# Masks added by whole-array products, and two expert tiles' activations written straight to SBUF

## The edit

The mask is added by two products of 128 rows for each destination (heads group 0 and 1), both from mask_add, where there were four products of 64x64, two of them from the copy with swapped halves. The swapped copy, its 16 transfers and the waits on them go. In the expert part ScalarE writes the activations of the shared tile (tile 11 of 13) and of the last tile (tile 12) straight to the SBUF buffers `hid`, and VectorE's copy and product for these eight tiles go. For that, the last tile has a slot of its own, set to one once by GpSimd, and the routing rows are transferred into its rows 64 to 71; the other tiles share three slots instead of two. A PSUM bank of such a tile is free after the gate (s_z). VectorE makes the low halves of the last three tiles, not of two; ScalarE's activation of tile 50 comes ahead of the copy of tile 51; and five of VectorE's routing steps move behind the first half of the next row maximum and qk cut. The diff, cut:

```diff
-HID_SLOTS = 2
+HID_SLOTS = 3
-LATE_TILES = 2
+LATE_TILES = 3
...
+        def is_weighed(n):
+            return 0 <= n and n % TILES < SHARED_TILE
+        def hid_of(n):
+            return hid[:, HID_SLOTS if n % TILES == TILES - 1 else n % HID_SLOTS]
+        def hid_ready(eng, n):
+            if is_weighed(n):
+                eng.wait_ge(s_hid, routed(n) + 1)
+            elif n >= 0:
+                eng.wait_ge(s_act, n + 1)
+        def z1_free(eng, n):
+            if is_weighed(n):
+                eng.wait_ge(s_hid, routed(n) + 1)
+            elif n >= 0:
+                eng.wait_ge(s_z, n + 1)
...
-            def swap_mask(k):
-                sp.wait_ge(s_mask, k + 1)
-                for a in (0, 64):
-                    sp.dma_start(mask_swap[a:a + 64, k % MASK_RING], mask_add[64 - a:128 - a, k % MASK_RING])\
-                        .then_inc(s_swap[k % MASK_RING], 16)
...
             def fill_last_rows(c):
-                need(sp, s_hid, TILES * c)
-                sp.dma_start(last_rows[BIAS_ROW:BIAS_ROW + E, :], routing[:, c * CHUNK:(c + 1) * CHUNK])\
+                sp.wait_ge(s_rest, 1)
+                need(sp, s_hid_lo, TILES * c)
+                sp.dma_start(hid_of(TILES - 1)[BIAS_ROW:BIAS_ROW + E], routing[:, c * CHUNK:(c + 1) * CHUNK])\
                     .then_inc(s_last_rows, 16)
...
-                    pool.memset(last_rows[:], 1.0).then_inc(s_ones, 1)
-                    pool.memset(act_last[:], 0.0).then_inc(s_rest, 1)
...
+            pool.wait_ge(s_v, PAIRS)
+            pool.memset(hid_of(TILES - 1), 1.0).then_inc(s_rest, 1)
             for n in range(ALL_TILES - LATE_TILES):
...
             def silu(n):
                 act_e.wait_ge(s_z, n + 1)
+                k = REST if n % TILES == TILES - 1 else P
+                if is_weighed(n):
+                    o = z1_bank[n % Z_RING]
+                else:
+                    if k == P:
+                        act_e.wait_ge(s_hid_lo, n - HID_SLOTS + 1)
+                    else:
+                        act_e.wait_ge(s_rest, 1)
+                        need(act_e, s_hid_lo, n - TILES + 1)
+                    o = hid_of(n)
+                act_e.activation(o[0:k], z[0:k, n % Z_RING], ACT.Silu).then_inc(s_act, 1)
             def cut_hi(n):
+                hid_ready(act_e, n)
                 if n % TILES == TILES - 1:
-                    need(act_e, s_hid, n - TILES + 1)
-                k = REST if n % TILES == TILES - 1 else P
-                act_e.activation(act_of(n)[0:k], z[0:k, n % Z_RING], ACT.Silu).then_inc(s_act, 1)
-            def cut_hi(n):
-                act_e.wait_ge(s_hid, n + 1)
+                    act_e.wait_ge(s_last_rows, 16 * (n // TILES) + 16)
...
             for n in range(ALL_TILES + 2):
                 behind_attention(n)
-                if 2 <= n < ALL_TILES:
+                if 2 <= n < ALL_TILES - 1:
                     copy_z3(n)
                 if 1 <= n <= ALL_TILES:
                     silu(n - 1)
+                if n == ALL_TILES - 1:
+                    copy_z3(n)
...
                 if j == 6:
-                    route(0, 13, 22)
+                    route(0, 13, 17)
...
                 if j == 5:
                     route(0, 2, 7)
+                if j == 6:
+                    route(0, 18, 22)
...
             def weigh(n):
-                c, m = tile_of(n)
                 dve.wait_ge(s_act, n + 1)
-                if m < SHARED_TILE:
-                    dve.wait_ge(s_rows[routed(n) % WEIGHT_RING], 16 * row_dmas(n))
-                if m == TILES - 1:
-                    dve.wait_ge(s_last_rows, 16 * c + 16)
-                need(dve, s_hid_lo, min(n - HID_SLOTS + 1, ALL_TILES - LATE_TILES))
-                k = n % HID_SLOTS
-                if m == SHARED_TILE:
-                    dve.tensor_copy(hid[:, k], act_of(n)).then_inc(s_hid, 1)
-                else:
-                    rows_m = weight_rows[:, routed(n) % WEIGHT_RING] if m < SHARED_TILE else last_rows[:]
-                    dve.scalar_tensor_tensor(hid[:, k], act_of(n), ecols_sb[:, 2, m:m + 1], rows_m,
-                                             ALU.add, ALU.mult).then_inc(s_hid, 1)
+                dve.wait_ge(s_rows[routed(n) % WEIGHT_RING], 16 * row_dmas(n))
+                need(dve, s_hid_lo, n - HID_SLOTS + 1)
+                m = n % TILES
+                dve.scalar_tensor_tensor(hid_of(n), z1_bank[n % Z_RING], ecols_sb[:, 2, m:m + 1],
+                                         weight_rows[:, routed(n) % WEIGHT_RING], ALU.add, ALU.mult).then_inc(s_hid, 1)
...
-                if n:
+                if is_weighed(n - 1):
                     weigh(n - 1)
...
             def add_mask(o, b, way):
-                for g, held in ((0, mask_add), (1, mask_swap)):
-                    for a in (0, 64):
-                        to = (a + 64 * g) % P
-                        m = held[a:a + 64, b // 2 % MASK_RING, b % 2, way * P:(way + 1) * P]
-                        pe.matmul(o[to:to + 64, g, :].rearrange("p (n k) -> p n k", n=G),
-                                  ident_bf[a:a + 64, a:a + 64],
-                                  m.rearrange("p (n k) -> p n k", n=1).broadcast_to([64, G, P]),
-                                  start=True, stop=False, skip_group_check=True)
+                m = mask_add[:, b // 2 % MASK_RING, b % 2, way * P:(way + 1) * P]
+                for g in range(2):
+                    pe.matmul(o[:, g, :].rearrange("p (n k) -> p n k", n=G), ident_bf[:],
+                              m.rearrange("p (n k) -> p n k", n=1).broadcast_to([P, G, P]),
+                              start=True, stop=False, skip_group_check=True)
...
             def layer1(n):
                 if m == TILES - 1:
-                    pe.wait_ge(s_hid, n - Z_RING + 1)
+                    z1_free(pe, n - Z_RING)
...
```

More of the change, by code:

```diff
@@ L102, in build @@
         mask_add = sb("mask_add", [P, MASK_RING, 2, 2 * P], BF16)
-        mask_swap = sb("mask_swap", [P, MASK_RING, 2, 2 * P], BF16)
         stack = sb("stack", [P, STACK_RING, 2, GROUP, 2 * P], BF16)
@@ L148, in build @@
         weight_rows = sb("weight_rows", [P, WEIGHT_RING, CHUNK])
-        last_rows = sb("last_rows", [P, CHUNK])
         z3 = stack[:, 0].rearrange("p w i t -> p (w i t)").bitcast(F32).rearrange("p (k t) -> p k t", t=CHUNK)
@@ L154, in build @@
         hid = xin[:].rearrange("p k i c -> p k (i c)")
-        act_last = sb("act_last", [P, CHUNK])
         hid_hi = sb("hid_hi", [P, HID_RING, CHUNK], F32R)
@@ L171, in build @@
         s_bo = sem("s_bo")
-        s_ones = sem("s_ones")
         s_rest = sem("s_rest")
@@ L186, in build @@
         s_mask = sem("s_mask")
-        s_swap = sems("s_swap", MASK_RING)
         s_xn_t = sem("s_xn_t")
@@ L293, in stored @@
             return 16 * (k // 2 + 1) + (16 if k % 2 == 0 else 0)
-        def act_of(n):
-            return act_last[:] if n % TILES == TILES - 1 else z1_bank[n % Z_RING]
+        def is_weighed(n):
[12 more added lines that the diff above has]
+                eng.wait_ge(s_z, n + 1)
         def qk_of(k, w):
@@ L414, in _ @@
                     store_parts(j + 3)
-                if pair_exists(j + 3):
-                    swap_mask(j + 3)
                 if 3 <= j + 5 < PAIRS:
@@ L427, in fill_rows @@
                     c_old, m_old = divmod(r - WEIGHT_RING, SHARED_TILE)
-                    sp.wait_ge(s_hid, TILES * c_old + m_old + 1)
+                    sp.wait_ge(s_hid, SHARED_TILE * c_old + m_old + 1)
                 c, m = tile_of(n)
@@ L443, in store_result @@
                              x1[:, 4 * c:4 * c + 4, :]).then_inc(s_out, 16)
-            sp.wait_ge(s_ones, 1)
             for c in range(CHUNKS):
@@ L570, in cut_hidden @@
                 need(pool, s_layer2, n - HID_RING + 1)
-                pool.tensor_tensor(hid_lo[:, n % HID_RING], hid[:, n % HID_SLOTS], hid_hi[:, n % HID_RING],
+                pool.tensor_tensor(hid_lo[:, n % HID_RING], hid_of(n), hid_hi[:, n % HID_RING],
                                    ALU.subtract).then_inc(s_hid_lo, 1)
@@ L745, in _, with cut_hi @@
             act_e.wait_ge(s_const, N_CONST)
-            act_e.wait_ge(s_rest, 1)
             def silu(n):
                 act_e.wait_ge(s_z, n + 1)
-                if n % TILES == TILES - 1:
-                    need(act_e, s_hid, n - TILES + 1)
-                k = REST if n % TILES == TILES - 1 else P
-                act_e.activation(act_of(n)[0:k], z[0:k, n % Z_RING], ACT.Silu).then_inc(s_act, 1)
-            def cut_hi(n):
-                act_e.wait_ge(s_hid, n + 1)
+                k = REST if n % TILES == TILES - 1 else P
[9 more added lines that the diff above has]
+                act_e.activation(o[0:k], z[0:k, n % Z_RING], ACT.Silu).then_inc(s_act, 1)
+            def cut_hi(n):
+                hid_ready(act_e, n)
+                if n % TILES == TILES - 1:
+                    act_e.wait_ge(s_last_rows, 16 * (n // TILES) + 16)
```

(28 more changed lines are left out.)

## The program it belongs to

```python
def xattn(query, key_in, value, mask, ...):           # 16 heads of 8
    q, k, v = (_split_heads(t @ w.T + b) for ...)
    scores = jnp.einsum('bhqd,bhkd->bhqk', q, k) / jnp.sqrt(8.0)
    scores = jnp.where(mask == 0, -1e9, scores)       # mask: int32, 16 x 128 x 128
    attn = jax.nn.softmax(scores, axis=-1)
    return merge_heads(jnp.einsum('bhqk,bhkd->bhqd', attn, v)) @ w_out.T + b_out
def ffn(x, ...):                                      # 8 experts of 176, 2 chosen, and a shared one
    scores = jax.nn.softmax(xf @ gate_w.T, axis=-1)
    _, idx = lax.top_k(scores + gate_b, 2)
    rw = zeros((T, 8)).at[arange(T)[:, None], idx].add(take_along_axis(scores, idx, -1))
    h = silu((einsum('td,edh->teh', xf, w1) + b1) * (einsum('td,edh->teh', xf, w3) + b3))
    y = einsum('te,ted->td', rw, einsum('teh,ehd->ted', h, w2) + b2)
    return y + (silu((xf @ sw1 + sb1) * (xf @ sw3 + sb3)) @ sw2 + sb2)
x = x + tanh(g_xattn) * xattn(_layernorm(x), ctx, ctx, mask)
x = x + tanh(g_ffn) * ffn(_layernorm(x))
```

## Where the time went without the edit

| | before |
|---|---|
| median of 3 runs | 248.19 us (247.43 to 249.02) |
| profiled execution: time / span | 247.83 us / 246.0 us |
| granted TensorE clock, mean | 0.991 of full |
| PE busy | 214.7 us (87%), 2042 products |
| DVE busy | 176.9 us (72%) |
| ACT busy | 166.7 us (68%) |
| POOL busy | 157.0 us (64%) |
| mask products (L1105) | 256, of 64x64 by 512 columns |
| DMA moved | 30.97 MB, 28709 packets |

### Its profile

How to read it: one execution, slowest core, us unless ns; L and a number is a source line. 1 busy time by engine, 2 the same in 40 slices (tenths; PEclk the granted TensorE clock), 3 DMA queues, 4 the chain that set the end, 5 groups by cost and what they waited for, 6 DMA issues and landing times.

```text
span 246.0 us, 5830 instructions
## 1 busy us (share of the span) xinstructions
PE 214.7 (87%) x2042; PEld 152.1 (62%) x2043; DVE 176.9 (72%) x389; ACT 166.7 (68%) x320; POOL 157.0 (64%) x209
## 2 busy tenths in 40 slices
PE   1596678895899999879999999898999999999973
PEld 0243245563676756546676788666778888888841
DVE  3755676979589788884599848799757666767662
ACT  2211255674677775749798779996888978987871
POOL 6769463867698675738539785555557666766640
PEclk9998899999999999999999999999999999999999
DMA  6536776968556544220935342042372654165101
GB/s 207 177 114 200 211 210 156 264 183 216 142 144 174 168 126 130 64 54 7 136 77 135 114 104 88 23 110 93 136 155 54 138 157 133 43 136 160 52 0 44
DMA packets 28709, 30.97 MB, mean 126 GB/s; under 512 B 4392, under 2 KB 21032, under 8 KB 28680
## 3 DMA queue, kind: packets, MB, share of 16 engines
q1 hardware_dynamic: 26896, 29.60, 44.8%
q10 hardware_dynamic: 760, 0.79, 1.1%
q0 software_dynamic: 1024, 0.21, 0.5%
HBM read 25.07 MB, written 4.26 MB: 119 GB/s over the span
## 4 chain that ended last, share of the span: by engine, by line
PE 24%; POOL 24%; issue 20%; DVE 11%; DMA 11%; ACT 4%; ACTq 2%; SPq 1%; POOLq 1%; DVEq 0%
POOL hid_lo L571 22%; DMA stack<-max_t 4%; DVE neg_max L844 4%; PE bank L1165 3%; DMA parts_scratch<-qk_parts 3%; PE score_banks L1129 3%; PE score_banks L1105 3%; DMA stack<-parts_scratch 2%; PE prob_banks L1105 2%; ACTq L324 2%; DMA xin<-xc 2%; PE prob_banks L1142 2%; SPq L375 1%; DVE qk_rest L823 1%; PE bank L1089 1%
## 5 line engine op out<-in xcount | busy, mean ns | idle before, releaser
L571 POOL TENSOR_TENSOR hid_lo<-xin,hid_hi 128x512 fp32r<-128x512 f32 x50 | 66.0, 1321 | 39.4 <-ACT hid_hi L758 38.3
L844 DVE TENSOR_REDUCE neg_max<-score_banks 128x8 f32<-128x1024 f32 x32 | 39.0, 1220 | 18.3 <-PE score_banks L1129 18.2
L624 ACT ACTIVATE probs<-prob_banks 128x1024 f32<-128x1024 f32 x32 | 32.5, 1015 | 13.4 <-PE prob_banks L1142 13.4
L512 POOL DMA_DIRECT2D stack<-max_t x32 | 19.6, 614 | 23.1 <-ACT max_t L617 23.0
L758 ACT ACTIVATE hid_hi<-xin 128x512 fp32r<-128x512 f32 x52 | 32.5, 625 | 1.5 <-DVE xin L1023 1.2
L1335 PE MATMUL bank<-hid_lo,we_hi 128*128 128x512 f32 x52 | 20.8, 401 | 1.2 <-POOL hid_lo L571 0.6
L1329 PE MATMUL bank<-hid_hi,we_hi 128*128 128x512 f32 x52 | 21.4, 411 | 0.3 <-ACT hid_hi L758 0.3
L950 DVE SCALAR_TENSOR_TENSOR stack<-score_banks,ecols_sb,stack 128x512 f32<-128x512 f32 (+1 forms) x18 | 13.4, 747 | 10.0 <-PE score_banks L1251 6.7
L1330 PE MATMUL bank<-hid_hi,we_lo 128*128 128x512 f32 x52 | 20.5, 395 | 0.0
L950 DVE SCALAR_TENSOR_TENSOR stack<-prob_banks,ecols_sb,stack 128x512 f32<-128x512 f32 (+1 forms) x17 | 12.7, 747 | 8.6 <-PE prob_banks L1251 6.2
L1105 PE MATMUL score_banks<-mask_add,ident_bf 64*64 64x512 bf16 x64 | 13.1, 404 | 5.7 <-DVE neg_max L844 5.6
(11 more groups left out here) (171 smaller groups left out, 615.2 us busy)
## 6 DMA issues: line engine op xcount, KB each, us to landing
weight_rows<-routing_scratch SPq DMA_DIRECT2D x16, 256.0 KB, 3.4
parts_scratch<-qk_parts SPq DMA_DIRECT2D x7, 384.0 KB, 3.8
stack<-parts_scratch SPq DMA_DIRECT2D x14, 192.0 KB
we_in<-experts SPq DMA_DIRECT2D x7, 312.0 KB, 4.8
xin<-xc SPq DMA_DIRECT2D x8, 256.0 KB, 4.4
mask_in<-mk SPq DMA_DIRECT2D x8, 256.0 KB, 3.1
stack<-parts_scratch SPq DMA_DIRECT2D x14, 128.0 KB
weight_rows<-routing_scratch SPq DMA_DIRECT2D x8, 224.0 KB, 3.3
```

The costliest lines, as they stand in the source:

```text
L571: pool.tensor_tensor(hid_lo[:, n % HID_RING], hid[:, n % HID_SLOTS], hid_hi[:, n % HID_RING], ALU.subtract).then_inc(s_hid_lo, 1)
L624: act_e.activation(probs[:, n % PROB_RING], prob_banks[:, :, :], ACT.Exp, scale=QSCALE)\
L844: dve.tensor_reduce(neg_max[:, b % 2, :, 0, G * h:G * h + G], score_banks[:, :, :].rearrange("p g (h k) -> p g h k", h=G), AX.X, ALU.max, ...
```

## Forecast, written ahead of the run

The prediction took TensorE to bound the kernel in attention and experts. It summed 248.2 us + 8.5 lost to the masks - 2.7 back from experts, tail and transfers = 254.0 us, range 249.8 to 259.0.

## Measured

Change in run time: +1.3%.

| | before | after |
|---|---|---|
| median (range, runs) | 247.90 us (244.78 to 250.24, 20) | 250.05 us (248.86 to 252.60, 20) |
| ratio | | 1.0128 (95%: 1.0092 to 1.0163), that is 3.2 us (2.3 to 4.0) |
| profiled execution: time / span | 247.83 / 246.0 us | 251.95 / 250.1 us |
| PE busy | 214.7 us (87%) | 225.1 us (90%) |

A forecast was written before the change was run, and what follows sets the result against it.

The forecast's parts named there:

- Step 1: Attention masks: two whole-array products in sequence cost 0.21 us more on score_banks, 0.13 to 0.21 on prob_banks, 11 to 13.5 in all.
- Step 2: Attention: TensorE's idle time and early waits for transfers absorb part of the masks' added work; 8.5 us counted as lost.
- Step 3: Late attention: the removed transfers, about 1 MB of 31, were on no long wait; 0.5 us back at most.
- Step 4: Experts: shorter TensorE bank waits around chunks' last tiles, some 1 us; last weighing off the tail's chain, about 1.2 us.
- Step 5: VectorE's moved routing steps, late in attention: the prediction gave them no term, pricing them at nothing.
- the forecast 2.7: Experts, tail and removed transfers together: 2.7 us come back.

## Review

### Why the direction was right and the loss smaller than forecast

**The main cause.** The kernel is 3.2 us slower (2.3 to 4.0) because a mask that took one pass of TensorE now takes two. The four 64x64 products of before filled four different quadrants and ran side by side, 0.24 us for all; two products of the whole array follow one another, 0.43 us. With this part alone the kernel was 6.8 us slower (4.4 to 9.3; by the plain medians 3.6), and with four 64x64 products arranged so that only two fit side by side it was 6.2 us slower (4.8 to 7.7), each mask taking what two whole-array products take. The rest of the change, alone, made it 2.5 us faster (1.3 to 3.8). As the whole came to 3.2 us, the masks' share, with whatever the removed transfers gave back, is about 5.7 us.

The Trainium skill, "TensorEngine Tiling (Array Packing)", section "Tiling Modes", says that tiles of the array work independently and can run in parallel, with four tiles of 64x64. The traces agree: four products within 0.24 us when they take four tiles, 0.46 us when they take two.

**Step 1, the work added to TensorE: right.** The prediction had 0.21 us more on one mask of a quarter (the step of eight heads of one batch, 32 of them in attention) and 0.13 to 0.21 on the other, 11 to 13.5 us in all. Measured from starts: 0.19 and 0.21 us, 12.8 us in all.

**Step 2, how much of it is lost: mis-sized, and this is the step that failed.** The prediction took 8.5 us of it as lost, and about 5.7 us were. (Run times alone do not settle this: with the two-pass masks and the transfers kept the kernel was 7.2 us slower, with an interval from 4.9 to 9.5. The stages below do, behind row maximum 15.) Its own terms do not give 8.5 either: it named 0.19 us of idle time a quarter, 6 us in 32, and early waits for transfers on top, but took only 2.5 to 5 us off its 11 to 13.5. VectorE takes one row maximum in each quarter; numbered 0 to 31, their starts mark the stages in the profiled executions. From row maximum 15 to 28 attention took 3.45 us longer (35.76 to 39.21), 0.27 us a quarter out of 0.40, and that is the very rate of 8.5 us in 32 quarters. So the prediction had the late rate right and applied it to the early quarters too, where no cost shows. From row maximum 6 to 14 the kernel before took 22.86 us, the one with the masks alone 22.82, and the one with these masks and the transfers kept 22.96; the spread of this stage is wider than that (22.04 us in another kernel with one-pass masks, 24.22 in the whole change), so a cost of some tenths is not ruled out. There TensorE had waited for transfers into the stack. Waits of TensorE from 30 to 66 us, before:

```profile
PE prob_banks L1142 <- DMA stack<-max_t: 4.7, 3, 3.1
...
PE score_banks L1129 <- DMA stack<-parts_scratch: 0.6, 1, 0.6
```

With the masks alone it waited for no transfer there, with the whole change 1.3 us, and with everything but the masks changed 3.2 us: the added passes ran in the time of these waits. The 3.1 us in that first row is one late transfer of 6.94 us; it is why the stage from maximum 14 to 15 took 5.64 us in that execution, and not something that the change removed: it was 3.61 us in another kernel with the same masks and transfers, and 3.00 us in the one with two-pass masks and the transfers kept.

**Not foreseen: a VectorE instruction that the new timing runs into.** In all five kernels with two-pass masks a routing instruction of 32 elements a row, which takes 0.19 us otherwise, took 2.1 to 2.7 us, and the row maximum behind it (number 29) came 4.4 us after the one ahead of it, not 3.3 (5.0 with the transfers kept). Kernel with the masks alone, VectorE and then GpSimd:

```profile
103.88 2.10 DVE L913 SCALAR_TENSOR_TENSOR r_bias<-r_sel,r_bias 128x32 f32<-128x32 f32 x1
```

```profile
103.09 1.22 POOL L502 DMA_DIRECT2D stack<-max_t  x2 [1.45 <-ACT max_t L607]
104.33 1.52 POOL L495 TENSOR_TENSOR we_lo<-we_in,we_hi 128x624 fp32r<-128x624 f32 x1
```

It ends 0.13 us after GpSimd's subtraction (with the transfers kept it took 2.69 us and ended 0.06 us after the next subtraction too). In the three kernels with one-pass masks it was over before that subtraction began. The kernel before, VectorE and then GpSimd:

```profile
102.13 0.19 DVE L924 SCALAR_TENSOR_TENSOR r_bias<-r_sel,r_bias 128x32 f32<-128x32 f32 x1
```

```profile
101.65 1.22 POOL L512 DMA_DIRECT2D stack<-max_t  x2 [1.12 <-ACT max_t L617]
102.88 1.52 POOL L505 TENSOR_TENSOR we_lo<-we_in,we_hi 128x624 fp32r<-128x624 f32 x1
```

Here it took 0.19 us in the midst of the same transfer issues, so the issues alone do not hold it. Of the 1.1 us in that quarter about 0.27 is what two-pass masks cost in every late quarter; the other 0.8 is a collision that the later timing brings, not TensorE's work. No run took it away by itself, and it is a reading of traces. The Trainium skill, "SBUF — State Buffer", section "SBUF: two separate sides", says that VectorE and GpSimd share one pair of ports, held for a whole instruction while the other blocks, also for a VectorE instruction with two SBUF inputs against a GpSimd one that reads SBUF. The trace agrees in the end, close to the subtraction's; the VectorE instruction is shown as started 0.45 us ahead of the subtraction, and what held it in that time stays open.

**Step 3, the transfers of the swapped copy: 0.5 us back at most. Within what was measured.** With them kept beside the new masks the kernel was 0.8 us slower, with them removed from the old masks (in a kernel that adds the mask with its row halves exchanged to half of the heads) 0.7 us faster, and neither can be told from nothing. At the start something may be lost: without the wait on them filler products ran early, TensorE idled 2.50 instead of 1.43 us before the first scores, and in that execution its clock was at 1.2 GHz from 22 to 26 us and longer. With twelve filler products for seven it was up there, fell later, and the kernel was no faster (ratio 1.0141 to the kernel before, 1.0128 without the added filler).

**Step 4, the experts: 1 us in bank waits, wrong; the tail 1.2 us, right.** The forecast was that TensorE would wait less for banks around each chunk's last tiles, and that the last weighing would leave the chain. ScalarE makes one high half for each of the 52 tiles; from high half 0 to 48 all eight kernels, before, after and the six variants, took 107.50 to 107.53 us. TensorE is full there, and eight fewer VectorE instructions, a third slot and earlier free banks did not move one tile. The tail gave 1.57 us (11.93 to 10.36 us from high half 48 to the end); against the kernel with the masks alone (11.63 us) it gave 1.27, as the three kernels without the transfers but with the old expert part took 0.3 us less there than before, for a reason not looked into. Before, the last weighing waited for GpSimd's low half of the tile whose slot it took:

```profile
238.42 0.75 DVE L1023 SCALAR_TENSOR_TENSOR xin<-act_last,ecols_sb,last_rows 128x512 f32<-128x512 f32 x1 [1.31 <-POOL hid_lo L571]
```

After, ScalarE makes that tile's values and high half one behind the other:

```profile
242.40 0.63 ACT L765 ACTIVATE xin<-stack 48x512 f32<-48x512 f32 x1 [0.15 <-DVE stack L965]
242.94 1.13 ACT L772 ACTIVATE hid_hi<-xin 128x512 fp32r<-128x512 f32 x2
```

**Step 5, left out of the sum: the moved routing steps.** Five small VectorE steps no longer stand ahead of row maximum 30, which came 3.04 us after number 29 in the whole change (3.11 with the masks put back), for 4.20 before. From row maximum 29 to the first high half the change gave 0.9 to 1.0 us (22.91 to 22.02 us with the old masks, 23.65 to 22.67 with the new ones). So what came back is 1.57 + 0.9, 2.5 us, near the forecast 2.7 by another path: that the two agree is luck.

Added up from stages behind row maximum 15: masks +3.45 (maxima 15 to 28) + 1.1 (28 to 29) + 0.74 (29 to the experts, 22.91 to 23.65), tail -1.57, routing -0.98: +2.7 us, against 3.2 measured (2.3 to 4.0). The profiled execution after was 4.1 us longer: from row maximum 0 to 6 it took 2.7 us more, with a longer time at the lower clock, from 6 to 14 it took 1.4 us more, and it did not have the late transfer (2.6 us less from 14 to 15). Such early differences come and go between executions, and single traces do not tell whose they are.

### What to carry to other kernels

A product that fills a quadrant is not a quarter of the array's work wasted if its neighbours run beside it: before small products are merged into whole ones, count the passes by their starts in the timeline, not by instructions or busy time. Price added work by the stage, since here 0.40 us a quarter showed no cost while TensorE had waits for transfers to run it in, and cost 0.27 us later; and part a trace by landmarks in several executions before believing a gain of some us at its start. In the stretch where TensorE was full, work taken from the others gave nothing until the tail.

### What the runs showed of the hardware

- Four 64x64 products of bf16 by 512 columns in the four different quadrants took 0.24 us together, also where two of them read the same rows of the same tile as the others; with the quadrants used twice they took 0.46 us, about as two products of 128x128 (0.43 us).
- A VectorE instruction of 0.19 us took 2.1 us (2.7 in one kernel) when GpSimd's subtraction began about 0.45 us after its start, in each of five kernels; beside GpSimd's transfer issues alone it took 0.19 us in three.
- TensorE's clock was at 1.2 GHz for some us between 20 and 36 us in seven of eight profiled executions, behind stretches in which it idled or had little to do. In the eighth (two-pass masks, transfers kept) it stayed at 2.4 GHz, with 1.44 us of idle time before the first scores against 1.43 in the kernel before. With five more filler products the fall came between 32 and 34 us, not between 20 and 22 us, in one execution of each.
